# Two-hop graph layer on one core: strip 0 of the adjacency handled in two halves of 128 columns

**Trace summary.** The page is one execution under the profiler, slowest core; times in us unless marked ns, Lnnn a source line. Parts: engine busy times, 40 slices in busy tenths (PEclk is TensorE's granted clock), DMA queues, the critical chain, the costliest instruction groups (busy, mean ns, idle before and its releaser), DMA issues.

```text
span 381.8 us, 9918 instructions
## 1 busy us (share of the span) xinstructions
PE 368.2 (96%) x4094; PEld 168.5 (44%) x4094; DVE 276.1 (72%) x270; ACT 214.4 (56%) x423; POOL 160.1 (42%) x165
## 2 busy tenths in 40 slices
PE   6898999999999999999999999999999999999992
PEld 6753545554545463334333333333343333635441
DVE  5997775998777676914992797299459928987436
ACT  4828755848546728128904960792388059573232
POOL 3899723614516426156024605150642336057005
PEclk9999999999999999999999999999999999999998
DMA  7999999999999999992999599979959995920003
GB/s 235 352 349 348 348 349 349 348 350 347 349 348 348 348 348 348 347 324 74 330 347 348 183 350 348 291 238 348 348 175 354 349 348 178 348 64 2 3 2 139
DMA packets 106080, 107.92 MB, mean 283 GB/s; under 512 B 2376, under 2 KB 104776, under 8 KB 106056
## 3 DMA queue, kind: packets, MB, share of 16 engines
q1 hardware_dynamic: 105760, 107.55, 88.2%
q10 hardware_dynamic: 296, 0.02, 0.1%
HBM read 106.25 MB, written 1.31 MB: 282 GB/s over the span
## 4 chain that ended last, share of the span: by engine, by line
PE 89%; SPq 4%; DMA 4%; DVE 2%; ACT 0%; issue 0%
PE banks L729 37%; PE banks L717 23%; PE banks L699 20%; PE banks L741 9%; DMA a_in<-in_adj_dram 4%; SPq L245 3%; DVE a_in L634 1%; PE banks L804 1%; SPq L237 1%; DVE var L626 0%; SPq L241 0%; SPq L240 0%; ACT a_in L463 0%; DVE a_in L638 0%; DVE a_in L621 0%
## 5 line engine op out<-in xcount | busy, mean ns | idle before, releaser
L546 DVE STREAM_TRANSPOSE at<-a_in 128x1024 f32<-128x1024 f32 x160 | 183.7, 1211 | 30.2 <-issue 23.2
L299 POOL TENSOR_TENSOR moved<-a_in,zero_sb 32x512 f32<-32x512 f32 x120 | 123.9, 1032 | 187.6 <-DMA a_in<-in_adj_dram 179.9
L729 PE MATMUL banks<-at,t_rep 32*64 32x512 f32 x2560 | 140.9, 589 | 0.0
L412 ACT COPY moved<-a_in 32x512 f32<-32x512 f32 x200 | 123.1, 616 | 20.9 <-DMA a_in<-in_adj_dram 16.1
L729 PEld LDWEIGHTS banks<-at,t_rep 32*64 32x64 f32 x2560 | 55.4, 132 | 83.7 <-issue 82.9
L699 PE MATMUL banks<-a_in,e_sb 128*64 128x256 f32 x800 | 88.8, 380 | 1.9 <-DMA a_in<-in_adj_dram 1.9
L717 PE MATMUL banks<-a_in,e_sb 128*64 128x512 f32 x400 | 86.7, 592 | 0.0
L424 ACT COPY tT_q<-tT_sb 32x256 f32<-32x256 f32 x160 | 64.5, 403 | 21.2 <-DVE tT_sb L559 17.7
L699 PEld LDWEIGHTS banks<-a_in,e_sb 128*64 128x64 f32 x800 | 56.5, 137 | 36.8 <-issue 6.6
L417 ACT COPY tT_hi<-banks 64x256 f32<-64x256 f32 x20 | 7.4, 369 | 98.2 <-PE banks L717 65.7
L717 PEld LDWEIGHTS banks<-a_in,e_sb 128*64 128x64 f32 x400 | 28.5, 137 | 57.4 <-issue 57.4
(11 more groups left out here) (51 smaller groups left out, 92.9 us busy)
## 6 DMA issues: line engine op xcount, KB each, us to landing
a_in<-in_adj_dram SPq DMA_DIRECT2D x100, 1024.0 KB, 9.8
resid<-in_x_dram SPq DMA_DIRECT2D x5, 256.0 KB, 4.0
out_dram<-a_in SPq DMA_DIRECT2D x5, 256.0 KB, 2.0
at<-in_L_gnn_W_u_dram SPq DMA_DIRECT2D x2, 16.0 KB, 3.5
at<-in_L_gnn_W_i_dram SPq DMA_DIRECT2D x2, 16.0 KB, 3.1
at<-in_L_gnn_par_u_dram ACTq DMA_DIRECT2D x1, 0.0 KB
at<-in_L_gnn_par_i_dram ACTq DMA_DIRECT2D x1, 0.0 KB
at<-in_L_gnn_diag_u_dram ACTq DMA_DIRECT2D x1, 8.0 KB, 3.9
```

Source lines behind the costliest of these rows:

```text
L299: gp.tensor_tensor(dst, src, zero, ALU.subtract).then_inc(last_moved[b], 1)
L412: s.copy(dst, src).then_inc(last_moved[b], 1)
L546: v.transpose(dst, src).then_inc(turned[b][g], TURN // 2)
L729: ins = t.matmul(acc[h * D:(h + 1) * D, a, :], t_rep[a * Q:(a + 1) * Q, b, (k - a) % KQ, :], rows, start=(begin and k == 0), stop=(end and ...
```

**Starting point.**

- time, median of 3 runs: 383.57 us (383.37 to 383.64)
- profiled execution: 383.6 us, span 381.8 us, granted clock 0.996
- TensorE matmul busy: 368.2 us, 96% of the span
- VectorE, ScalarE, GpSimd busy: 276.1, 214.4, 160.1 us
- chain that ended last: TensorE 89%, DMA 4%, SyncE's queue 4%, VectorE 2%
- TensorE in strip 0's projection (L699): starts at 17.74 us, 8.85 us for 80 matmul records of 256 columns
- TensorE's apply_last of strip 1 (L741): starts at 58.62 us
- TensorE idle ahead of L699 in the whole span: 1.9 us, all for loads of the adjacency
- VectorE's add of the halves of t (L559), its turn of t (L566): 670 ns and 683 ns

**Reference program.**

```python
h = jnp.maximum(_layernorm(x), 0.0)                 # x: 5120 x 64
u = par_u[0] * par_u[1] * (diag_u[:, None] * h[:2048] @ W_u) + h[:2048]
i = par_i[0] * par_i[1] * (diag_i[:, None] * h[2048:] @ W_i) + h[2048:]
e = jnp.concatenate([u, i], axis=0)                 # 5120 x 64
y = adj @ (adj.T @ e)                               # adj: 5120 x 5120, float32
out = x + layernorm(y) * ln_gamma + ln_beta + h
```

**Patch.** Strip 0's five loads become ten, of 128 columns each: first the left halves of all chunks, then the right halves. TensorE projects the left half into one PSUM bank and the right half into another. The copy of the upper half of t, the add, the eight-copy spread and the turn are done once for each half, and so are the block turns of chunks 0 to 3. The 32-row product of strip 0 is split in two halves of 64 matmul records; the first comes ahead of strip 1's first chunks of projection. apply_last of strip 0 stays whole. On ScalarE, the copy and spread of strip 1's t now come ahead of the quadrant copies of strip 1's last chunk. On TensorE, two rather than three chunks of strip 2's projection stand ahead of strip 1's product. Nothing is changed from the loops on. The semaphore declarations are left out of the diff.

```diff
@@ -227,6 +234,8 @@
 
             if not peeled:
                 engine.wait_ge(last_turned[b], i * TURN)
+            elif b == 0:
+                engine.wait_ge(first_landed[LAST], TURN)
             engine.wait_ge(a_landed[b * CHUNKS + LAST], (i + 1) * TURN)
 
         with nc.Block() as block:
@@ -245,9 +254,14 @@
                     sp.dma_start(a_in[:, slot, :, :], adj_rows[c][:, :, bass.ds(column, W)])\
                         .then_inc(a_landed[slot], 16)
 
-                for b in range(2):
+                for half in range(2):
                     for c in range(CHUNKS):
-                        load(b, c, b * W)
+                        sp.dma_start(a_in[:, c, :, half * P:(half + 1) * P],
+                                     adj_rows[c][:, :, half * P:(half + 1) * P])\
+                            .then_inc(a_landed[c] if half else first_landed[c], 16)
+                for c in range(CHUNKS):
+                    load(1, c, W)
+
                 def load_pair(i, released_by):
                     for b in range(2):
                         for c in range(CHUNKS):
@@ -424,18 +438,37 @@
                             s.copy(tT_q[a * Q:(a + 1) * Q, half, :],
                                    both[half * Q:(half + 1) * Q, a * Q:a * Q + W]).then_inc(tT_spread, 1)
 
+                def copy_hi_half(half):
+
+                    if half == 0:
+                        act.wait_ge(first_projected, TURN)
+                    else:
+                        act.wait_ge(projected[0][LAST], TURN)
+                    s.copy(tT_hi[0:D, half * P:(half + 1) * P], t_ps[D:P, half, 0:P])\
+                        .then_inc(tT_hi_copied if half else first_hi_copied, 1)
+
+                def spread_half(half):
+                    act.wait_ge(tT_made if half else first_tT_made, 1)
+                    for a in range(QUADRANTS):
+                        for h in range(2):
+                            s.copy(tT_q[a * Q:(a + 1) * Q, h, half * P:(half + 1) * P],
+                                   tT_sb[h * Q:(h + 1) * Q, half, a * Q:a * Q + P])\
+                                .then_inc(tT_spread if half else first_tT_spread, 1)
+
                 def strip(i, b):
                     move_last(i, b, False)
                     copy_hi(i, b)
                     spread(i * 2 + b)
 
-                copy_hi(0, 0)
-                spread(0)
+                for half in range(2):
+                    copy_hi_half(half)
+                    spread_half(half)
 
                 move_last(0, 0, True)
-                move_last(0, 1, True)
+
                 copy_hi(0, 1)
                 spread(1)
+                move_last(0, 1, True)
                 with act.Fori(1, WIDE) as i:
                     for b in range(2):
                         strip(i, b)
@@ -576,12 +609,43 @@
                     turn_last(i, b)
                     turn_t(i * 2 + b, b)
 
-                turn_chunk(0, 0, 0)
-                turn_chunk(0, 0, 1)
-                turn_chunk(0, 0, 2)
-                add_halves(0, 0)
-                turn_chunk(0, 0, 3)
-                turn_t(0, 0)
+                def turn_chunk_half(half, g):
+                    dve.wait_ge(a_landed[g] if half else first_landed[g], TURN)
+                    for h in range(2):
+                        src = a_in[:, g, h * HALF:(h + 1) * HALF, half * P:(half + 1) * P]\
+                            .rearrange("p r (k j) -> p r k j", j=Q)
+                        dst = at[:, 0, half * QUADRANTS:(half + 1) * QUADRANTS, h, g, :]\
+                            .rearrange("p k (r i) -> p r k i", i=Q)
+                        v.transpose(dst, src).then_inc(turned[0][g], TURN // 4)
+
+                def add_halves_half(half):
+                    dve.wait_ge(tT_hi_copied if half else first_hi_copied, 1)
+
+                    def twice(t):
+                        return t.unsqueeze(1).to_broadcast([D, 2, P])
+
+                    v.tensor_tensor(tT_sb[0:D, half, :].rearrange("p (w n) -> p w n", w=2), twice(t_ps[0:D, half, 0:P]),
+                                    twice(tT_hi[0:D, half * P:(half + 1) * P]), ALU.add)\
+                        .then_inc(tT_made if half else first_tT_made, 1)
+
+                def turn_t_half(half):
+                    dve.wait_ge(tT_spread if half else first_tT_spread, 2 * QUADRANTS)
+                    src = tT_q[:, :, half * P:(half + 1) * P].rearrange("p h (k j) -> p h k j", j=Q)
+                    dst = t_rep[:, 0, half * QUADRANTS:(half + 1) * QUADRANTS, :].rearrange("p k (h d) -> p h k d", h=2)
+                    v.transpose(dst, src).then_inc(t_made if half else first_t_made, 1)
+
+                turn_chunk_half(0, 0)
+                turn_chunk_half(0, 1)
+                add_halves_half(0)
+                turn_chunk_half(0, 2)
+                turn_chunk_half(0, 3)
+                turn_t_half(0)
+                turn_chunk_half(1, 0)
+                add_halves_half(1)
+                turn_chunk_half(1, 1)
+                turn_chunk_half(1, 2)
+                turn_t_half(1)
+                turn_chunk_half(1, 3)
 
                 dve.wait_ge(x_plus_h, CHUNKS)
                 turn_chunk(0, 1, 0)
@@ -755,23 +819,56 @@
                     for lag, step in ((0, turn_h), (1, times_w)):
                         if 0 <= n - lag < CHUNKS:
                             step(n - lag)
+
+                def project_half(half, c):
+                    pe.wait_ge(a_landed[c] if half else first_landed[c], TURN)
+                    for r in range(CHUNK):
+                        o = (r % 2) * D
+                        ins = t.matmul(t_ps[o:o + D, half, 0:P], e_sb[:, c * CHUNK + r, :],
+                                       a_in[:, c, r, half * P:(half + 1) * P],
+                                       start=(c == 0 and r < 2), stop=(c == CHUNKS - 1 and r >= CHUNK - 2))
+                        if r >= CHUNK - 2:
+                            if half:
+                                ins.then_inc(projected[0][c], TURN // 2)
+                            elif c == LAST:
+                                ins.then_inc(first_projected, TURN // 2)
+
+                def apply_rows4_half(half):
+                    for g in range(ROWS4):
+                        pe.wait_ge(turned[0][g], (half + 1) * TURN // 2)
+                    for k in range(half * QUADRANTS, (half + 1) * QUADRANTS):
+                        for a in range(QUADRANTS):
+                            for h in range(2):
+                                rows = at[a * Q:(a + 1) * Q, 0, k, h, :, :].rearrange("p g n -> p (g n)")
+                                block = half * QUADRANTS + (k - a) % QUADRANTS
+                                ins = t.matmul(acc[h * D:(h + 1) * D, a, :], t_rep[a * Q:(a + 1) * Q, 0, block, :], rows,
+                                               start=(k == 0), stop=False)
+                                if k == KQ - 1:
+                                    ins.then_inc(applied[0], TURN // (2 * QUADRANTS))
+
                 for c in range(CHUNKS):
                     pe.wait_ge(e_made, c + 1)
-                    project_chunk(0, 0, c)
-
+                    project_half(0, c)
+                for c in range(CHUNKS):
+                    project_half(1, c)
+
+                pe.wait_ge(first_t_made, 1)
+                apply_rows4_half(0)
+
+                pe.wait_ge(tT_made, 1)
                 project_chunk(0, 1, 0)
                 project_chunk(0, 1, 1)
                 pe.wait_ge(t_made, 1)
-                apply_rows4(0, 0, begin=True)
+                apply_rows4_half(1)
                 for c in range(2, CHUNKS):
                     project_chunk(0, 1, c)
                 apply_last(0, 0, begin=True)
-                for c in range(CHUNKS - 2):
+                for c in range(2):
                     project_chunk(1, 0, c)
                 pe.wait_ge(t_made, 2)
                 apply_rows4(0, 1)
                 apply_last(0, 1)
-                for c in range(CHUNKS - 2, CHUNKS):
+                for c in range(2, CHUNKS):
                     project_chunk(1, 0, c)
                 with pe.Fori(1, WIDE - 1) as i:
                     project(i, 1)
```

More of the change, by code:

```diff
@@ L145, in gnn_kernel @@
         w_landed = sem("w_landed")
+        first_landed = [sem(f"first_landed{c}") for c in range(CHUNKS)]
+        first_projected = sem("first_projected")
+        first_hi_copied = sem("first_hi_copied")
+        first_tT_made = sem("first_tT_made")
+        first_tT_spread = sem("first_tT_spread")
+        first_t_made = sem("first_t_made")
         a_landed = [sem(f"a_landed{s}") for s in range(2 * CHUNKS)]
```

**Effect.** Change in run time: +0.39%.

The changed kernel takes 385.02 us (median of 6 runs, 384.97 to 385.32) against 383.53 us measured beside it: a ratio of 1.0039, 95% interval 1.0028 to 1.0049. It is slower by about 1.5 us, which is clear of the noise but only 0.4%. The span of the profiled execution grows from 381.8 to 383.3 us.

A forecast was written before the change was run, and what follows sets the result against it. TensorE was taken to bound the kernel behind the prologue. A gain of at most 1.9 us would be given back in strip 1, net +0.2 us, plus 0.3 us for late loads: 384.1 us, range 383.2 to 385.8.

The forecast's parts named there:

- the hoped-for gain: Ahead of strip 1's first two chunks: half a product and the earlier half-t fill TensorE's idle 0.81 and 1.06 us, at most 1.9 us.
- The rate of the small packets: Strip 0's loads: a fixed share per packet gives 290 GB/s at 512 bytes, so strip 0 lands about 2.9 us later.
- The term for the late loads: Strip 0's 2.9 us lateness: slack of 1.2 to 1.5 us and waiting for t hide most; 0.3 us added.
- The wait for t: Strip 1's product: t ready at 49.0 us, TensorE arriving at about 48; this was to help hide strip 0's lateness.
- The chain in strip 1: Add, spread and turn, then ten quadrant copies behind the spread and turn_last end at 57.0 us against 56.8 before: net +0.2 us.
- The way to 382.0 us: Strip 1: t and the moved chunk ready in time, so 1.6 us net stay; faster had chance 0.14.

**Why the prediction came out as it did.**

The time (385.02 us) lay inside the stated range of 383.2 to 385.8 us, but nearly 1 us above the point of 384.1. "Slower" had been given the lower chance, 0.36 against 0.50 for no change; at +0.4% the result is clear of the noise on the slower side, though by a margin of 2% it would still count as the same. The main cause of the measured +1.5 us is that strip 0 in 512-byte packets makes every later load 2.7 us late, twice the slack of 1.4 us that the load of strip 3's last chunk had: TensorE starts that chunk at 72.14 us, right behind its landing. Just under this limit lies a second one: the new order of work in strip 1 costs 1.3 us by itself. And nothing stands against them, because the hoped-for gain did not come.

- **The rate of the small packets was forecast right, in part by luck.** The forecast took 290 GB/s and 2.9 us from the rates at 2 KB and 1 KB; measured are 291 GB/s and 2.7 us. Worked out again, a fixed share per packet from 375 to 386 GB/s at 2 KB and 350 at 1 KB gives 295 to 309 GB/s at 512 bytes, and strip 0's 5.24 MB at 290 instead of 350 GB/s give 3.1 us, so the two figures were better than their working. With only strip 0's loads halved the kernel before took 386.76 us, 3.1 us more. The Trainium skill's "DMA: Bandwidth & Descriptors", in its Specifications, puts the smallest transfer that reaches line rate at 512 bytes. This trace disagrees for these loads: 291 GB/s against 350 at 1 KB. The same page, under "Why small descriptors are slow (HBM only)", names a fixed overhead per packet, and the trace agrees in kind.
- **The term for the late loads was too low.** The forecast had slack of 1.2 to 1.5 us and the wait for t hide most of the 2.9 us and added 0.3 us. The wait for t hid nothing, since TensorE did not wait for strip 1's t, and the forecast names no use of a load behind strip 1. The tight uses come there, where nothing waited before. In the kernel before strip 3's last chunk landed near 69.3 us (GpSimd's copies of it start at 69.83, 0.49 us behind the landing as in the trace after, 72.58 and 72.09), and TensorE took it up at about 70.7 (apply_last at 72.47 less one chunk of 1.73): slack 1.4 us. A delay of 2.7 us less 1.4 leaves 1.3 us, and the loads are in order in a busy queue, so no stage in between makes it good. When the share of strip 0 in small packets was cut from five fifths to three and to two, with a third chunk ahead of strip 1's product so that the chain in strip 1 did not hold TensorE, the time went 385.40, 384.12, 383.58 us, the last equal to the kernel before.
- **The gain of up to 1.9 us did not come, though the pace of the halves was right.** The forecast took 56 ns a record for the half projections, and they run at 54 to 55. But in place of 1.9 us ahead of strip 1 TensorE waited 1.1 us for right halves inside strip 0 and about 0.3 us for the rows of e (by the starts of its records), which the shorter pieces now overtake, and the product of strip 0 in two pieces with strip 1's first two chunks between took 10.85 us (28.33 to 39.18), where 7.05 and twice 1.73 would be 10.5. At strip 1's third chunk the two kernels stood level, 39.18 and 39.34 us.
- **The chain in strip 1 was read rightly, its start was not.** The forecast had the spread, the ten copies and turn_last end at 57.0 us for +0.2 us; they ended at 58.0, for +1.2 us. VectorE's turn of strip 1's chunk 3 ended 0.4 us later than assumed, and the add behind it waited 0.4 us more for strip 1's projection, which had gained nothing. That order alone, in the kernel before, cost 1.3 us (384.92 us). But it is not what ends last in the changed kernel: with a third chunk ahead of strip 1's product the 0.9 us wait vanished, a wait of 1.1 us for a late load came in its place, and the time was 385.40 us.
- **The two losses run beside each other and do not add.** In the changed kernel the chain alone would have let strip 3's last chunk start at 71.87 us; the late load moved that by 0.3 us to 72.14. That this equals the 0.3 us of the forecast is chance: the forecast meant what slack would leave of the delay, and that was 1.3 us.
- **The way to 382.0 us** needed both t in time and loads in time. With all of strip 0 loaded whole and the computation still halved, TensorE idled 2.6 us inside the left half and the kernel took 385.9 us. The changed kernel with the new order in strip 1 kept and only its loads on time was not tried; by the 71.87 us above it would be only about 0.3 us faster, which is an estimate.

**What to carry to other kernels.**

Where a queue of loads is full from the start, expect a delay in its first loads to reach the later ones: here 2.7 us stood unchanged three strips on. Its price is the delay less the smallest slack of any later use, so list landing against use for several stages on, including those with no wait today. Finer loads cost by the byte: here two fifths of the first strip in small packets just broke even, and no mix that was tried beat the kernel before. When a wait vanishes and the time stays, look for the second limit that had been hidden under it before crediting the fix.

**What the runs showed of the hardware.**

With strip 0 loaded whole and still computed in halves (385.90 us), TensorE stood idle for 2.6 us after 64 records and then ran at half clock for about 3.5 us in the one execution that was profiled. Windows of PE in that kernel: us, busy and records, granted clock, DMA share, GB/s:

```profile
22.00:24.00 2.00, 0.00 (x0) 1.00 1.11 350
24.00:25.00 1.00, 0.48 (x9) 1.00 1.09 346
25.00:26.00 1.00, 1.00 (x16) 0.60 1.10 347
26.00:27.00 1.00, 1.00 (x14) 0.50 1.10 349
27.00:28.00 1.00, 1.00 (x13) 0.50 1.10 349
28.00:29.00 1.00, 1.00 (x17) 0.70 1.10 346
29.00:30.00 1.00, 1.00 (x23) 1.00 1.10 348
```

0.50 is 1.2 GHz, 1.00 is 2.4 GHz. The counts also take in records that still run from the window before, so they are not rates; by the starts of the records one begins every 107 ns at the lower level and every 55 ns at the upper. Five of the ten executions of this kernel took 1.75 us longer than the others by the medians, which is what this stretch costs; that the clock fell in all five is likely, but only one was profiled. The fall starts behind the idle stretch, while TensorE is busy again. In the profiled execution with only the loads halved, an idle stretch of 1.8 us was followed by no fall (1.00 in every window from 20 to 40 us).
